# A four-layer graph network: plain rows go back to node order before the last layer, counts are taken once, and one transpose is moved a step ahead

## The edit

- In `gate2`, while the tiles with sums run, the 49 plain tiles that were stored some 49 steps earlier are loaded again and scattered by GpSimd to node order, into `x_a`.
- `mean3` now has 147 turns. First all 98 tiles of `x_a` in node order run as plain tiles, two in each step, loaded and stored with whole rows; the rows of nodes with in-edges that come out of them are stale. Then the 49 tiles with sums run, and only these are scattered, over the stale rows. The plain tiles leave out the copy of the product to SBUF: statistics and the last scaling read PSUM. The last layer norm's root takes its bias on ScalarE.
- `prepare` counts once instead of twice; inverse counts go with each row as a third number behind its features. GpSimd makes a quarter of the high-digit masks and DVE the others.
- In `gate0` the transposes of `h0` and their copy are made a step ahead (`item_at(-1)`).

```diff
+    def moments(self, nc, dve, t, parts, used):
+        wait(dve, used, t.n + 1 - self.slots)
+        for j, part in enumerate(parts):
+            last = nc.vector.bn_stats(self.stats[:, t.n % self.slots, j, :], part)
+        last.then_inc(self.stats_done, 1)
+        wait_alone(dve, self.stats_done, t.n + 1)
+        wait(dve, self.std_done, t.n + 1 - self.slots)
+        for j in range(J):
+            last = nc.vector.bn_aggr(self.mv[:, t.n % self.slots, j, :], self.stats[:, t.n % self.slots, j, :])
+        last.then_inc(self.mv_done, 1)
+    def deviation(self, nc, act, t, eps):
+        wait(act, self.mv_done, t.n + 1)
+        wait(act, self.inv_done, t.n + 1 - self.slots)
+        nc.scalar.activation(self.std[:, t.n % self.slots, :], self.mv[:, t.n % self.slots, :, 1], ACT.Sqrt,
+                             bias=eps[:, 0:1]).then_inc(self.std_done, 1)
...
+                if final and (t := item_at(5)) and t.has:
+                    wait(sp, stored[t.m % 2], 16 * (t.m // 2 + 1))
+                    wait_alone(sp, back_scattered[t.m % 4], 64 * (t.m // 4))
+                    sp.dma_start(back_x[:, t.m % 4, :, :], part_tile(x_out, HT + t.m, 0, D)
+                                 ).then_inc(back_loaded[t.m % 4], 16)
+            over_items(5 if final else 0, step)
...
+                if final and (t := item_at(6)) and t.has:
+                    wait(pool, ids_made, 1)
+                    wait(pool, back_loaded[t.m % 4], 16 * (t.m // 4 + 1))
+                    pool.nop(nofuse=True)
+                    for j in range(J):
+                        nc.gpsimd.indirect_dma_start(
+                            out=x_nodes[:, :],
+                            out_offset=bass.IndirectOffsetOnAxis(ap=g["node_at"][:, HT + t.m, j:j + 1], axis=0),
+                            in_=back_x[:, t.m % 4, j, :], in_offset=None).then_inc(back_scattered[t.m % 4], 16)
...
-                if initial and (t := item_at(0)):
+                if initial and (t := item_at(-1)):
...
+                if final and (t := item_at(0)) and t.n == HT + 1:
+                    wait(dve, id_done, HT)
+                    nc.vector.tensor_copy(g["node_at"][:, HT:NT, :], g["tails"][:, HT:NT, :, 0]).then_inc(ids_made, 1)
...
-                    nc.scalar.activation(g["node_f"][:, t.tile, :], x[:, t.slot4, :, 1], ACT.Copy
+                    nc.scalar.activation(g["tails"][:, t.tile, :, :], x[:, t.slot4, :, 1:3], ACT.Copy
...
-                if initial and (t := item_at(0)):
+                if initial and (t := item_at(-1)):
...
+class Turn:
+    def __init__(self, q):
+        self.n, self.slot, self.slot4, self.slot8 = q, q % 2, q % 4, q % 8
+        self.has = q >= NT
+        self.m = q - NT
+        self.tile = self.m if self.has else q
+TURNS = NT + HT
+PAIRS = NT // 2
+def over_turns(lag, step):
+    for now in range(BEHIND + PAIRS + HT + lag):
+        def edges_at(behind):
+            return Tile(now - behind) if 0 <= now - behind < ET else None
+        def turns_at(behind):
+            k = now - BEHIND - behind
+            if not 0 <= k < PAIRS + HT:
+                return []
+            return [Turn(2 * k), Turn(2 * k + 1)] if k < PAIRS else [Turn(NT + k - PAIRS)]
+        step(edges_at, turns_at)
...
+            def step(edges_at, turns_at):
+                for t in turns_at(0):
+                    wait_alone(sp, x_turned, t.n - 7)
+                    if t.has:
+                        sp.dma_start(x[:, t.slot8, :, :], part_tile(x_in, t.tile, 0, D)
+                                     ).then_inc(x_loaded[t.slot8], 16)
+                    else:
+                        sp.dma_start(flat(x[:, t.slot8, :, :]), nm_tile(x_nodes, t)).then_inc(x_loaded[t.slot8], 16)
+                for t in turns_at(5):
+                    if not t.has:
+                        wait_alone(sp, y_done, t.n + 1)
+                        sp.dma_start(nm_tile(out_rows, t), flat(y[:, t.slot8, :, :])).then_inc(out_stored[t.slot8], 16)
+            over_turns(5, step)
...
+                for t in turns_at(5):
+                    if t.has:
+                        if t.m == 0:
+                            wait(pool, ids_made, 1)
+                            for b in range(8):
+                                wait(pool, out_stored[b], 16 * plain_uses(NT - 8 + (b - NT) % 8))
+                        wait(pool, y_done, t.n + 1)
+                        pool.nop(nofuse=True)
+                        for j in range(J):
+                            nc.gpsimd.indirect_dma_start(
+                                out=out_rows[:, :],
+                                out_offset=bass.IndirectOffsetOnAxis(ap=g["node_at"][:, t.tile, j:j + 1], axis=0),
+                                in_=y[:, t.slot8, j, :], in_offset=None).then_inc(scattered[t.slot8], 16)
...
+            def step(edges_at, turns_at):
+                made, turned = turns_at(1), turns_at(0)
+                for pair in range(2):
+                    for t in made[pair:pair + 1]:
+                        product(t)
+                    for t in turned[pair:pair + 1]:
+                        turn(t)
                 if e := edges_at(0):
                     sums.sum(pe, e)
-            over_items(1, step)
+            over_turns(1, step)
...
+                for t in turns_at(2):
+                    if not t.has:
+                        wait(dve, product_made, t.n + 1)
+                        ln.moments(nc, dve, t, [ps_v[t.n % 5][:, j * D:(j + 1) * D] for j in range(J)], ln.shift_done)
...
+                                g["tails"][:, t.tile, j, 1:2], v[:, t.slot, j, :], ALU.mult, ALU.add)
...
+                turned = turns_at(0)
+                applied = [t for t in turns_at(3) if not t.has]
+                for pair in range(2):
+                    for t in applied[pair:pair + 1]:
+                        apply(t, [ps_v[t.n % 5][:, j * D:(j + 1) * D] for j in range(J)])
+                    for t in turned[pair:pair + 1]:
+                        turn(t)
...
+                    nc.vector.tensor_copy(xh[:, t.n % 8, :, D:D + 3], tails[:, t.n, :, :]).then_inc(id_done, 1)
...
+            act.dma_start(inv_all[:, :, :], whole_list(g["inv_dst"])).then_inc(inv_loaded, 16)
...
-    HOT_BUFFERS = 4
+    HOT_BUFFERS = 8
...
+        link(vector.tensor_scalar(self.clipped[:, :], self.count[:, :], 1.0, None, ALU.max))
+        vector.reciprocal(self.inverse[:, :], self.clipped[:, :]).then_inc(self.lists_made, 1)
...
-            for c in range(ECOLS):
-                nodes.high_hot(pool, nc.gpsimd, c, digits)
+            for c in range(0, ECOLS, 4):
+                nodes.high_hot(pool, nc.gpsimd, c, digits, nodes.high_done_pool)
...
             for c in range(ECOLS):
                 nodes.count_column(pe, c)
-                ranks.count_column(pe, c)
...
             for c in range(ECOLS):
                 nodes.low_hot(dve, vector, c, digits)
-                ranks.high_hot(dve, vector, c, digits)
-                ranks.low_hot(dve, vector, c, digits)
+                if c % 4:
+                    nodes.high_hot(dve, vector, c, digits, nodes.high_done)
...
             nodes.make_pointers(dve, link, ones, spare, ps_off[0:NT, 1:2])
-            ranks.invert_counts(dve, link)
-            dve.wait_ge(turned, 3)
-            vector.tensor_copy(g["inv_n"][:, :, :].rearrange("p s j -> p j s"),
-                               ps_turn[:, :].rearrange("p (j s) -> p j s", j=J)[:, :, 0:HT])
...
+        gated_layer(nc, "gate2", g, 2, g["h_b"], D, g["by_pos"], g["ht_b"], None, None, g["x_c"], g["x_a"])
+        mean_layer(nc, "mean3", g, g["x_c"], g["x_a"], g["w_cat"][0:D, :], g["w_cat"][D:2 * D, :], out)
```

More of the change, by code:

```diff
@@ L386, in step @@
                     sums.gather(pool, e)
-            over_items(5, step)
+                if final and (t := item_at(6)) and t.has:
[7 more added lines that the diff above has]
+                            in_=back_x[:, t.m % 4, j, :], in_offset=None).then_inc(back_scattered[t.m % 4], 16)
+            over_items(6, step)
+            if final:
+                for b in range(4):
+                    pool.wait_ge(back_scattered[b], 64 * ((HT - b + 3) // 4))
         @block.tensor
@@ L546, in _, with plain_uses, scatter_uses, mean_layer @@
                     act.wait_ge(ht_stored[b], 16 * (NT // 2))
-def mean_layer(nc, name, g, x_in, w_x, w_agg, out_rows):
+class Turn:
[16 more added lines that the diff above has]
+        step(edges_at, turns_at)
+def plain_uses(q):
+    return (min(q, NT - 1) - q % 8) // 8 + 1 if q >= q % 8 else 0
+def scatter_uses(q):
+    return sum(1 for p in range(NT, q + 1) if p % 8 == q % 8)
+def mean_layer(nc, name, g, x_in, x_nodes, w_x, w_agg, out_rows):
     with ExitStack() as ctx:
@@ L563, in mean_layer @@
         y = f.sb("y", [P, 8, J, D])
-        ln = LayerNormBuffers(f, "ln", 2)
-        bank = [f.ps(f"bank{b}") for b in range(7)]
-        ps_x, ps_v, ps_a = bank[2], bank[3:5], bank[5:7]
+        eps = f.sb("eps", [P, 1])
```

(128 more changed lines are left out.)

43 lines of the change are left out of this document (20 added, 23 removed).

## What the kernel has to compute

```python
edge_index = jnp.stack([src, dst])
x = _layernorm(x + L0(x, edge_index, edge_attr))   # attention, then a feed-forward part
x = _layernorm(x + L1(x, edge_index))              # means over u=src, normalised rows
x = _layernorm(x + L2(x, edge_index))              # h = x @ lin_w.T + b, then three gated layers
x = _layernorm(x + L3(x, edge_index))              # the last layer
# one gated layer of L2:
m = h @ weight[i]
agg = segment_sum(m[src], dst)
h = gru_cell(agg, h)
# L3:
agg_mean = segment_sum(x[src], dst) / maximum(counts(dst), 1)[:, None]
out = concatenate([x, agg_mean], -1) @ weight
```

## Where the time went without the edit

| | before |
|---|---|
| median of 3 runs | 6061.08 us (6052.84 to 6063.02) |
| the profiled execution | 6055.72 us, span 6053.8 us |
| PE busy | 4469.4 us (74%) |
| DVE busy | 4287.6 us (71%) |
| ACT busy | 2700.4 us (45%) |
| POOL busy | 3821.1 us (63%) |
| `prepare`, 100 to 200 us | PE 80.85, DVE 92.51, POOL 77.62 us busy of 100 |
| `gate0` with sums, 3700 to 3800 us | PE 79.05, DVE 44.09, POOL 0.00 us busy of 100 |
| `mean3` plain, 5500 to 5600 us | PE 43.42, DVE 37.39, POOL 76.85 us busy of 100 |

### One profiled run, no edit

One profiled execution on the slowest core, in us unless ns is written; L12 is line 12 of the kernel. 1 busy time (PEld: TensorE's weight loads), 2 busy tenths in 40 slices (PEclk: granted clock), 3 DMA queues, 4 the chain that ended last, 5 costly groups with the idle time before them and its releaser, 6 DMA issues. The chain is left out here.

```text
span 6053.8 us, 77616 instructions
## 1 busy us (share of the span) xinstructions
PE 4469.4 (74%) x17376; PEld 2657.4 (44%) x17376; DVE 4287.6 (71%) x14121; ACT 2700.4 (45%) x6189; POOL 3821.1 (63%) x3479
## 2 busy tenths in 40 slices
PE   9699969999999456546775777767995669744464
PEld 3366645555555233335553443334443334344363
DVE  8588759999999644448896864468667889743353
ACT  0244436666666110028884443334443446522253
POOL 8677758888887688856777620057006642277777
PEclk9799979999999777769998999999998889866686
DMA  5133323232322333347885653346544444422232
GB/s 191 50 92 92 88 62 91 92 93 91 94 91 79 75 61 62 62 70 247 246 248 168 176 140 99 96 142 187 146 137 126 128 126 132 119 82 74 76 110 73
DMA packets 698051, 698.30 MB, mean 115 GB/s; under 512 B 120866, under 2 KB 509034, under 8 KB 697466
## 3 DMA queue, kind: packets, MB, share of 16 engines
q1 hardware_dynamic: 348362, 289.41, 17.5%
q0 software_dynamic: 117504, 209.42, 13.5%
q10 hardware_dynamic: 231728, 194.52, 9.6%
HBM read 380.11 MB, written 312.92 MB: 114 GB/s over the span
## 5 line engine op out<-in xcount | busy, mean ns | idle before, releaser
L401 PE MATMUL gate_bank<-gate_ht,gate_whh 128*128 128x512 f32 x1764 | 858.2, 610 | 1.8 <-ACT gate_ht L538 1.8
L268 POOL DMA_INDIRECT gate_rows<-h_a,by_pos x200 | 218.3, 1091 | 488.6 <-POOLq L117 427.8
L769 POOL DMA_INDIRECT xh<-mean_xh,mean_pos_all x392 | 376.5, 961 | 204.0 <-issue 123.5
L397 PE MATMUL gate_bank<-by_rank,gate_win 128*128 128x512 f32 x882 | 439.8, 598 | 85.9 <-issue 85.9
L1921 PE MATMUL back_ps_sums<-back_same,back_rows 128*128 128x512 f32 x400 | 286.9, 883 | 290.5 <-DMA back_rows<-x_a,back_idx 290.5
L401 PEld LDWEIGHTS gate_bank<-gate_ht,gate_whh 128*128 128x128 f32 x1764 | 338.5, 199 | 371.0 <-issue 368.9
L151 POOL DMA_INDIRECT ffn_rows<-att_sums,ffn_idx x392 | 423.9, 1082 | 115.2 <-issue 105.8
L596 POOL DMA_INDIRECT out<-mean_y,mean_node_at x392 | 381.4, 973 | 119.4 <-issue 117.6
L1348 PE MATMUL ffn_ps_h<-ffn_f1c,ffn_x1t 128*128 128x512 f32 x784 | 405.5, 599 | 6.9 <-DVE ffn_hs L1492 6.0
L1384 PE MATMUL ffn_ps_f<-ffn_hg,ffn_f 128*128 128x512 f32 x784 | 398.4, 610 | 15.4 <-ACT ffn_hg L1533 2.0
L519 ACT ACTIVATE gate_z<-gate_bank,gate_b_rz 128x512 f32<-128x512 f32 x294 | 201.4, 685 | 395.5 <-PE gate_bank L401 257.6
(11 more groups left out here) (275 smaller groups left out, 12758.5 us busy)
## 6 DMA issues: line engine op xcount, KB each, us to landing
back<-blank ACTq DMA_DIRECT2D x99, 264.0 KB, 4.3
mean_rows<-back SPq DMA_DIRECT2D x98, 264.0 KB
hp<-mean_xh SPq DMA_DIRECT2D x98, 264.0 KB
gate_x<-xh SPq DMA_DIRECT2D x98, 264.0 KB, 3.3
ffn_x<-in_x_in SPq DMA_DIRECT2D x98, 256.0 KB, 3.2
ffn_xr<-in_x_in SPq DMA_DIRECT2D x98, 256.0 KB
x_a<-ffn_y ACTq DMA_DIRECT2D x98, 256.0 KB
mean_x<-x_a SPq DMA_DIRECT2D x98, 256.0 KB
```

Of the source, the lines that this page charges most:

```text
L397: last = nc.tensor.matmul(bank_[:, :], win[:, c * D:(c + 1) * D], g["by_rank"][:, t.tile * SUPER:(t.tile + 1) * SUPER], start=True, stop=n ...
L401: last = nc.tensor.matmul(bank_[:, :], whh[:, c * D:(c + 1) * D], ht[:, t.slot4, :], start=not inputs, stop=True)
L769: nc.gpsimd.indirect_dma_start(out=g["xh"][:, :], out_offset=bass.IndirectOffsetOnAxis(ap=pos_all[:, t.n, j:j + 1], axis=0), in_=xh[:, t.n ...
```

## A guess before measuring

It took GpSimd to bound the last stage and PE the third gated layer's steps with sums. 6061 - 95 - 90 - 45 + 40 + 3 gave about 5872 us; expected 5870 us, 5795 to 5940 in 8 of 10 cases.

## Timing with the edit

Run time went down by 5.5%.

The changed kernel takes 5722.28 us (median of 8 runs, 5715.46 to 5727.06) against 6056.04 us beside it: a ratio of 0.9449, with a 95% interval of 0.9439 to 0.9459. The prediction, 5870 us with 5795 to 5940 us around it, had the direction, but the gain is 334 us where its terms add up to 187 us (its sum comes to 5874 us; it says about 5872).

A forecast was written before the change was run, and what follows sets the result against it.

The forecast's parts named there:

- the last stage: `mean3`: bound by GpSimd's 392 scatters and 200 gathers at about 1.3 us each; about 690 us instead of 785, minus 95.
- the third gated layer: `gate2`: GpSimd, at 6.5 us with pauses, takes over the limit from PE; plus 30, and 10 at the end.
- the preparation: `prepare`: two masks leave DVE, 78 and 61 us, high masks come, perhaps 60 us; with the inversion's tail gone, minus 45.
- the earlier transpose: `gate0`: h0's copy ready a step earlier ends PE's idle wait, 49 times 1.75 to 1.9 us, minus 90.
- the second histogram: `prepare`: its two masks, 78 and 61 us, leave DVE; part of the stage's minus 45.
- the second half: `mean3`, edge tiles: keeps GpSimd's pace, four scatters or 5.2 us a step, about 255 us for 49 steps.
- the plain half of the last stage: `mean3`, two plain tiles beside one edge tile: DVE and ACT set the pace, 7.7 us for each of 51 steps, 393 us.

## Afterwards

### Why the prediction was right in direction and wrong in size

**The main cause is that GpSimd no longer sets the pace in two stages.** In the last stage the indirect DMAs went from 592 to 396 and the stage from 774.8 to 597.6 us; with 200 indirect DMAs put back, and nothing else, it took 794.0 us. The new work that pays for it, 49 tiles loaded again and scattered in the third gated layer, cost 33.5 us: without it that layer fell from 759.9 back to 726.2 us. Net, that is 144 us. In the preparation, giving VectorE three quarters of GpSimd's masks brought another 70 us: with all of them back on GpSimd that stage took 188.3 us instead of 118.0 us. Together that is 214 of the 334 us; the earlier transpose (96 us) and the second histogram (some 20 us) stand beside it.

**Right: GpSimd bounds the last stage, and its scatters then set the second half.** The prediction took 1.3 us for each indirect DMA with its pause and 255 us for the 196 scatters. Measured are 1.26 us for each (first scatter at 5460.2 us, last at 5706.8 us, 195 steps between them).

**Wrong in size: the plain half of the last stage, 7.7 us a step estimated, 6.17 us measured.** The prediction said that VectorE and ScalarE would set this pace, and put 51 such steps at 393 us. At the measured step they take 315 us, which is 78 of the 92 us by which the stage came out below the 690 us expected (before, it took 774.8 us, not the 785 us that the prediction started from). VectorE does set the pace: one more mask of 0.60 us in its sequence made the step 0.53 us longer. ScalarE does not: 20 us more of its time in each 100 us changed nothing. The prediction gives no working for the 7.7 us, so what made it too high stays open. But VectorE has no such amount of work. The mean durations of its seven groups of instructions add up to 321 us over the 49 pairs of tiles, 6.6 us a step, and even that counts time twice, since instructions of one engine overlap: the statistics have a mean of 280 ns, but 85.8 us busy for 392 of them is 219 ns each, and four took 0.88 us in the timeline, not 1.12 us. By busy time the seven groups come to 272.6 us, 5.6 us a step. The estimate lies 1.1 us a step above even that sum, which is room for waits that the runs do not show.

**Wrong: the preparation, 45 us predicted, 90 us measured.** The step that failed was to read VectorE's masks, 78 and 61 us of busy time that go away, as what the loop waited for. The pace was GpSimd's mask of 0.75 us: with one histogram, but all high masks on GpSimd, VectorE stood idle for part of each column, a column still took 0.75 us, and the stage took 188.3 us against 118.0 us. So the move of three quarters of the masks to VectorE, which the prediction entered as a cost of 60 us, was worth 70 us, and the second histogram only some 20. On VectorE these masks cost 42.6 us of busy time, not 60.

**Right: the earlier transpose, 90 us predicted, 96 us measured.** The 49 pauses of 1.75 us in which TensorE stood idle come to 86 us and are gone: in the steps with sums it went from 79 to 100 us busy in 100 us. With the transposes put back in their old step the layer took 716.9 us instead of 620.0 us.

**Right in total, off in place: the third gated layer, 40 us predicted, 33.5 us measured.** GpSimd does take over as the slowest there, with 6.45 us a tile, as the 6.5 us estimated, against 5.96 us of TensorE. The prediction put 30 us into the steps and 10 us at the end. But TensorE runs ahead of GpSimd for half of the steps and ends only 7 us later than before; the other 26 us come due behind it, where the last norms wait for the last scatters.

**Open:** the attention stage, whose code did not change, took 596.2 us instead of 606.2 us. In the six other runs, all with the changed kernel's code in that stage, it took 587 to 596 us, so it differs by some 9 us from run to run by itself. No run isolates why.

### What to carry to other kernels

Before pricing work that leaves an engine, take a window in the steady part of the loop: a busy total over the whole loop has its slow start in it (GpSimd's masks, 153.6 us busy and 23.6 us idle, but no gap at all from 100 to 170 us). Where several engines stand without a gap, as TensorE, VectorE and GpSimd did there, the window does not tell which one sets the pace; a run that takes work from the others and leaves one as it was does. In a sequence on one engine, mean durations overlap and their sum was too high (6.6 us against a step of 6.17 us), while busy times leave out the short gaps and were too low (5.6 us): read the distance from one step's first instruction to the next one's. And where an engine's instruction count sets a stage (here indirect DMAs, 1.26 us each in the last stage), recomputing rows that will be overwritten can be cheaper than addressing them singly: 49 more tiles were computed in the last stage, and it became 177 us shorter, for 33.5 us in the layer before it.

### What was not expected of the hardware

VectorE's bf16 mask of 128x256 took 0.27 us where GpSimd stood idle (at 59.74 us of the changed kernel), and 0.455 us on the mean with all high masks on GpSimd, beside a GpSimd that hardly paused. The Trainium skill, "SBUF — State Buffer", section "Who interferes with whom", says that VectorE in a two-port mode and GpSimd share one pair of ports, and that the second to issue blocks for the other's whole instruction. The direction agrees; the size does not look like a whole instruction of GpSimd, which is 0.75 us there: the mask grew by 0.19 us. No run shows in which mode the mask ran, or tests whether the ports are the reason.

The 196 indirect DMAs added to the third gated layer had hardly a price for TensorE as long as it ran ahead of GpSimd: transfers rose from 132 to 219 GB/s, and it made 266 instructions in 100 us against 268. Its later fall to 126 in 50 us came with GpSimd's order of work, not with the transfers, which stood at 211 GB/s by then.
